# The second layer's shared expert: gates and ups as the two halves of one product of 128 columns

## The chip, the cores and the metric

The kernel runs on all 8 cores of one Trainium2 chip. Each core takes its own 1,024 of the 8,192 tokens; weights are copied to all cores and the cores exchange nothing. The metric is the device time of one execution in microseconds (us), taken as that of the slowest core; lower is better.

## The reference, cut to what matters

Two layers, each an attention and a mixture of experts, with a layer norm behind each of the four. The change touches only the second layer's mixture of experts. Its width is I = 64 per expert, where the model's width is 128:

```python
I = 64; E = 32; TOP_K = 8
logits = flat @ gate_w.T
scores = _sigmoid(logits)                 # then the best 4 of 8 groups, then the best 8 experts
def body(acc, expert):
    wg, wu, wd, w = expert                # wg, wu: (64, 128), wd: (128, 64)
    h = _silu(flat @ wg.T) * (flat @ wu.T)
    return acc + w[:, None] * (h @ wd.T), None
out, _ = scan(body, zeros, (expert_gate, expert_up, expert_down, combine.T))
shared = _silu(flat @ shared_gate_w.T) * (flat @ shared_up_w.T) @ shared_down_w.T
out = out + shared
```

## The kernel before, in words

**Tiles and phases.** Everything lies with features on the partitions and tokens along the free axis. A core's 1,024 tokens are two groups of 512. The experts' hidden units are cut into tiles of 128: 20 tiles in the first layer, 17 in the second. In the second layer tile 0 is the shared expert alone, 64 real units and 64 of zeros (`padded`), and each of the tiles 1 to 16 holds two routed experts. Four phases follow each other, (layer 0, group 0), (0, 1), (1, 0), (1, 1), and the tiles are numbered through: phase 2 begins with tile 40, phase 3 with tile 57. These two are the shared expert's tiles of the second layer.

**One tile.** TensorE makes the gates (part 0) and the ups (part 1), each by `three_pass`: three matmuls of 512 columns with weights and tokens split into a high and a low half (lines 320 to 322). ScalarE takes the tanh of half the gates into `hid` (line 968). VectorE makes the silu from it and the gates (line 1349, counted by `s_ready`) and then multiplies by the ups (counted by `h_ready`): line 1355 for a routed tile, line 1357, with the factor 0.5, for a shared one. GpSimd multiplies a routed tile by the experts' weights per token (line 1456), and TensorE adds the down product into `F_ACC`, one fp32 product that the trace shows as two matmuls (line 755), or three for some tiles.

**Banks.** Gates and ups lie in a ring of PSUM banks: 3 banks in phases 0 to 2, 6 banks in phase 3. Part r of tile t sits in bank (2t + r) mod the ring's length, so it waits until whoever had the bank before is read. In a ring of 3 or of 6 that rule is

```python
held = 2 * t + r - len(F_RINGS[i])
if held >= 0:
    pe.wait_ge((s_ready, h_ready)[held % 2], FIRST_TILE[i] + held // 2 + 1)
```

A bank that held gates is free once the silu is made, one that held ups once the product is made.

**Order.** Each engine's work is written as threads (generators), and a string per engine says whose next step comes: PE_ORDER, ACT_ORDER, DVE_ORDER, POOL_ORDER, SP_ORDER. Engines work strictly in that order. `F` is a half tile on TensorE (`up`) and a step of `hidden` on VectorE, `E` a down product, `u` and `v` the attention's values with the norm and the routing behind it, `D` the second group's attention, which begins with the norm behind phase 1. Around tile 40 and tile 57 the strings are (the shared tile's first step in brackets):

```python
PE:  ...EE[F]FFEFEEEEuFFDFFE...        # tile 40: gates, ups; then tile 41 gates, E, tile 41 ups
DVE: ...FuFu[F]uFFDFFDFFFF...          # silu 40, u = grouped_after, product 40, silu 41, D = norm
PE:  ...EE[F]FFFFFFEEvFFEEEFFN...      # tile 57: gates, ups; 58, 59, then tile 60 gates
DVE: ...FvFv[F]vFFFF...                # silu 57, v = grouped_after, product 57
```

The `u` or `v` on VectorE right behind the shared tile's silu is `grouped_after`, the second half of the routing of that phase: some twenty small operations that end with `cw`, the experts' weights. On TensorE the next `u` or `v` turns `cw` (line 469), ScalarE copies it (line 817), SyncE stores it and loads it back as rows for GpSimd (`cw_dram`, `row_w`). The four `E` after tile 41's ups are the last down products of phase 1; the norm of `D` (line 1032) needs them.

Of the kernel before, what the change touches and what calls it, by code (L numbers as in the profile page):

```python
# [32 lines left out]
ALU = mybir.AluOpType  # L33
ACT = mybir.ActivationFunctionType
# [3 lines left out]
P = 128  # L38
# [9 lines left out]
L1_E, L1_HID = 32, 64  # L48
# [12 lines left out]
PHASES = ((0, 0), (0, 1), (1, 0), (1, 1))  # L61
# [3 lines left out]
FIRST_TILE = (0, NT[0], 2 * NT[0], 2 * NT[0] + NT[1], 2 * NT[0] + 2 * NT[1])  # L65
FIRST_ROUTED = (0, ROUTED[0], 2 * ROUTED[0], 2 * ROUTED[0] + ROUTED[1])
ALL_TILES = FIRST_TILE[-1]
HELD, HELD_HI = 8, 2
# [31 lines left out]
def divided(n):  # L100

    i, t = phase_of(n)
    return t in THREE_PASS[i]


def order_of_down(layer):

    first = DIVIDED[layer]
    return first + tuple(t for t in range(NT[layer]) if t not in first)


def phase_of(n):

    i = max(k for k in range(len(PHASES)) if FIRST_TILE[k] <= n)
    return i, n - FIRST_TILE[i]
# [39 lines left out]
def build(nc, xT, w_l0, early, late, second, gate, bias0, w_ffn0, w_ffn1, w_dn0, w_dn1, w_l1, out):  # L155
    ctx = ExitStack()
    with ctx:
        def sb(name, shape, dt=F32):
            return ctx.enter_context(nc.sbuf_tensor(name, shape, dt))

        def sem(name):
            return ctx.enter_context(nc.semaphore(name))
# [3 lines left out]
        F_ACC = bank[3]  # L166
# [11 lines left out]
        ffn_dn = sb("ffn_dn0", [P, L0_TILES * P]), sb("ffn_dn1", [P, L1_TILES * P])  # L178
# [21 lines left out]
        bias0_sb, half, warm = sb("bias0_sb", [P, L0_E]), sb("half", [P, TILES]), sb("warm", [P, TILES])  # L200
# [5 lines left out]
        hid = sb("hid", [P, HELD, GT])  # L206
# [86 lines left out]
        gate_ready, up_ready, th_ready, s_ready = (sem(f"f_{n}") for n in ("gate", "up", "tanh", "silu"))  # L293
        hid_hi_ready, hid_lo_ready = sem("f_hidden_hi"), sem("f_hidden_lo")
        dn_hi_done, dn_split = sem("down_hi_done"), sem("down_split")
        h_ready, w_ready, last_weighted = sem("f_h"), sem("f_weighted"), sem("f_last_weighted")
# [18 lines left out]
        def cols(g):  # L315
            return slice(g * GT, (g + 1) * GT)
# [23 lines left out]
        def ffn(which, t, part):  # L340
            return which[:, t * TILE_W + part * P:t * TILE_W + (part + 1) * P]
# [13 lines left out]
        def f_bank(n, part):  # L355

            i, t = phase_of(n)
            return F_RINGS[i][(2 * t + part) % len(F_RINGS[i])]

        def down_cols(layer, t):  # L360
            k = order_of_down(layer).index(t)
            return slice(k * P, (k + 1) * P)

        def down_part(c):

            layer, k = divmod(c, len(DIVIDED[0]) // TILES)
            return layer, slice(k * GT, (k + 1) * GT), DIVIDED[layer][TILES * k:TILES * (k + 1)]

        def last_use(c):

            layer, _, mine = down_part(c)
            return max(FIRST_TILE[i] + t for i in (2 * layer, 2 * layer + 1) for t in THREE_PASS[i] if t in mine)

        def weighted(n):

            i, t = phase_of(n)
            t -= SHARED[PHASES[i][0]]
            return FIRST_ROUTED[i] + t + 1 if t >= 0 else None
# [66 lines left out]
        def _(pe):  # L445
# [255 lines left out]
            def up():  # L701
                for n in range(ALL_TILES):
                    i, t = phase_of(n)
                    layer, g = PHASES[i]
                    xh, xl = x_hi[:, cols(g)], x_lo[:, cols(g)]
                    for r in range(2):
                        if r == 0:
                            if t == 0:
                                pe.wait_ge(lo_ready[g], 4 if layer else 2)
                            if t == 1 and i == len(PHASES) - 1:  # L710
                                pe.wait_ge(rexp_ready, 2 * GROUPS)
                            pe.wait_ge(w_split, t // 2 + 1 + (N_W0 + N_WA if layer else 0))
                        held = 2 * t + r - len(F_RINGS[i])
                        if held >= 0:
                            pe.wait_ge((s_ready, h_ready)[held % 2], FIRST_TILE[i] + held // 2 + 1)
                        elif i:
                            pe.wait_ge(h_ready, FIRST_TILE[i])
                        three_pass(f_bank(n, r)[:], ffn(ffn_hi, t, r), ffn(ffn_lo, t, r), xh, xl)\
                            .then_inc((gate_ready, up_ready)[r], 1)
                        yield  # L720

            def down():
                for n in range(ALL_TILES):
                    i, t = phase_of(n)
                    if t == 0 and i == 0:
                        pe.wait_ge(cwT_ready, 1)
                    if t == 0 and i:
                        pe.wait_ge(y_ready, (NORM_F0, NORM_F1)[PHASES[i - 1][0]][PHASES[i - 1][1]] + 1 - GROUPS)
                    if t == 0:
                        pe.wait_ge(dn_loaded[PHASES[i][0]], 16)  # L730
                    if n == ALL_TILES - 1:
                        for k in range(2):
                            c = slice(k * SEQ, (k + 1) * SEQ)
                            pe.wait_ge(last_weighted, k + 1)
                            last = nc.tensor.matmul(F_ACC[:, c], ffn_dn[1][:, down_cols(1, t)], hid[:, n % HELD, c],
                                                    start=False, stop=k == 1, skip_group_check=True)
                            if k == 0:
                                yield
                        last.then_inc(down_done, 1)
                        yield  # L740
                        continue
                    layer = PHASES[i][0]
                    if divided(n):
                        k, m = sum(divided(j) for j in range(n)), down_cols(layer, t)
                        pe.wait_ge(dn_split, len(DIVIDED[0]) // TILES * layer + m.start // GT + 1)
                        pe.wait_ge(hid_lo_ready, k + 1)
                        three_pass(F_ACC[:], dn_hi[:, m], dn_lo[:, m], hid_hi[:, k % HELD_HI, :], hid_lo[:, k % HELD_HI, :],
                                   start=False, stop=False, skip_group_check=True).then_inc(down_done, 1)
                        yield
                        continue  # L750
                    if weighted(n):
                        pe.wait_ge(w_ready, weighted(n))
                    else:
                        pe.wait_ge(h_ready, n + 1)
                    nc.tensor.matmul(F_ACC[:], ffn_dn[layer][:, down_cols(layer, t)], hid[:, n % HELD, :],  # L755
                                     start=(t == 0), stop=(n == FIRST_TILE[i + 1] - 1),
                                     skip_group_check=True).then_inc(down_done, 1)
                    yield
# [28 lines left out]
        def _(act):  # L787
# [175 lines left out]
            def gates():  # L963
                for n in range(ALL_TILES):
                    act.wait_ge(gate_ready, n + 1)
                    if n >= HELD:
                        act.wait_ge(down_done, n - HELD + 1)
                    nc.scalar.activation(hid[:, n % HELD, :], f_bank(n, 0)[:], ACT.Tanh, scale=0.5).then_inc(th_ready, 1)  # L968
                    yield

            def high_halves():
# [55 lines left out]
        def _(dve):  # L1027
# [316 lines left out]

            def hidden():
                for n in range(ALL_TILES):
                    h = hid[:, n % HELD, :]
                    dve.wait_ge(th_ready, n + 1)
                    nc.vector.scalar_tensor_tensor(out=h, in0=h, scalar=1.0, in1=f_bank(n, 0)[:], op0=ALU.add,  # L1349
                                                   op1=ALU.mult).then_inc(s_ready, 1)  # L1350
                    yield
                    dve.wait_ge(s_ready, n + 1)
                    dve.wait_ge(up_ready, n + 1)
                    if weighted(n):
                        nc.vector.tensor_tensor(h, f_bank(n, 1)[:], h, ALU.mult).then_inc(h_ready, 1)  # L1355
                    else:
                        nc.vector.scalar_tensor_tensor(out=h, in0=f_bank(n, 1)[:], scalar=0.5, in1=h, op0=ALU.mult,
                                                       op1=ALU.mult).then_inc(h_ready, 1)
                    yield
                row = row_wait(dve, n)  # L1360
                dve.wait_ge(h_ready, n + 1)
                for k in range(2):
                    c = slice(k * SEQ, (k + 1) * SEQ)
                    nc.vector.tensor_tensor(h[:, c], h[:, c], row_w[:, row, c], ALU.mult).then_inc(last_weighted, 1)
                    yield
# [194 lines left out]
```

## Time and profile before

| | |
|---|---|
| timed runs, median (3 runs) | 327.15 us (326.87 to 327.2) |
| profiled execution, span of the slowest core (core 3) | 325.6 us |
| spans of the 8 cores | 322.9 to 325.6 us |
| TensorE busy in it | 312.5 us, 96% |
| VectorE, ScalarE, GpSimd busy | 235.1, 163.5, 168.0 us |
| mean granted TensorE clock, by core | 0.992 to 0.997 |

The span runs from the first to the last instruction of a core. No separate timing of the profiled execution is recorded; its span is 1.5 us under the median of the timed runs, and that is what lies around a span. Busy time is the union of an engine's instructions. A matmul's recorded length overlaps the next one's, so the distance between starts is its price in a stream.

### The profile page before, as it was taken

Reading aid. Unit: us, or ns where it says so; the run is one execution under the profiler, and the core shown is the slowest. Engines: PE = TensorE matmul, PEld = TensorE weight load, DVE = VectorE, ACT = ScalarE, POOL = GpSimd, SP = SyncE. Lnnn points to the kernel's source line nnn. Section 1 sums busy time; section 2 is a strip of 40 time slices with the busy share of each in tenths; the row PEclk is TensorE's granted clock in tenths of the full one; section 3 lists DMA queues with packets and bytes.
Section 4 is the critical chain, followed back from the end, with each engine's and each line's share of the span. In section 5 each row is a group of like instructions: output and inputs, shape, how many; then the busy total and the mean of one; then the engine's idle time right before and its main releaser. Section 6 shows DMA issues by size and latency. Waiting matters only on the chain.

```text
span 325.6 us, 5196 instructions; the slowest of 8 cores (322.9 to 325.6 us)
## 1 busy us (share of the span) xinstructions
PE 312.5 (96%) x1556; PEld 236.3 (73%) x1556; DVE 235.1 (72%) x672; ACT 163.5 (50%) x395; POOL 168.0 (52%) x181
## 2 busy tenths in 40 slices
PE   8889989999999999999999999999999999999991
PEld 8566976658777667888887676678888767666760
DVE  1798996969699779655573678787446367989973
ACT  3337374454355456667765342546766534325430
POOL 0034575655955458854465560584634545029941
PEclk9999999999999999999999999999999999999997
DMA  2690333491200822210000000486000000046701
GB/s 56 190 355 10 72 107 83 68 266 71 66 1 2 224 71 62 67 32 0 2 1 18 1 0 8 140 199 181 3 0 2 2 0 0 10 122 197 220 13 32
DMA packets 13151, 24.07 MB, mean 74 GB/s; under 512 B 2036, under 2 KB 3444, under 8 KB 12868
## 3 DMA queue, kind: packets, MB, share of 16 engines
q1 hardware_dynamic: 12708, 23.41, 25.5%
q10 hardware_dynamic: 416, 0.33, 0.5%
q8 instruction: 13, 0.21, 0.3%
q14 instruction: 14, 0.11, 0.1%
HBM read 23.05 MB, written 0.69 MB: 73 GB/s over the span
## 4 chain that ended last, share of the span: by engine, by line
PE 76%; DVE 11%; issue 4%; DMA 3%; ACT 2%; POOL 1%; DVEq 1%; POOLq 0%; ACTq 0%
PE bank L320 13%; PE bank L322 12%; PE bank L321 12%; PE bank L755 11%; PE bank L690 4%; PE bank L654 4%; PE bank L678 3%; PE bank L653 2%; PE bank L692 2%; PE bank L518 2%; DMA resid<-in_xT 2%; PE bank L580 2%; DMA raw<-in_w_l 2%; DVE scratch L1198 1%; DVE hid L1170 1%
## 5 line engine op out<-in xcount | busy, mean ns | idle before, releaser
L1456 POOL TENSOR_TENSOR hid<-hid,row_w 128x512 f32<-128x512 f32 x63 | 83.1, 1329 | 52.1 <-DVE hid L1355 34.2
L968 ACT ACTIVATE hid<-bank 128x512 f32<-128x512 f32 x74 | 44.2, 598 | 70.6 <-PE bank L322 48.8
L320 PE MATMUL bank<-x_hi,ffn_hi 128*128 128x512 f32 x148 | 70.0, 473 | 0.3 <-DVE hid L1355 0.3
L1349 DVE SCALAR_TENSOR_TENSOR hid<-hid,bank 128x512 f32<-128x512 f32 x74 | 50.4, 682 | 22.0 <-ACT hid L968 21.7
L322 PE MATMUL bank<-x_hi,ffn_lo 128*128 128x512 f32 x148 | 58.2, 393 | 0.0
L321 PE MATMUL bank<-x_lo,ffn_hi 128*128 128x512 f32 x148 | 58.0, 392 | 0.0
L755 PE MATMUL bank<-hid,ffn_dn 128*128 128x512 f32 x114 | 56.4, 594 | 0.0
L1355 DVE TENSOR_TENSOR hid<-bank,hid 128x512 f32<-128x512 f32 x64 | 44.0, 687 | 3.2 <-PE bank L322 1.8
L1444 POOL TENSOR_TENSOR scratch<-scratch 128x128 f32<-128x128 f32 x64 | 30.8, 507 | 27.9 <-DVE scratch L1331 27.8
L320 PEld LDWEIGHTS bank<-x_hi,ffn_hi 128*128 128x128 f32 x148 | 27.8, 188 | 14.9 <-issue 6.8
L321 PEld LDWEIGHTS bank<-x_lo,ffn_hi 128*128 128x128 f32 x148 | 27.9, 189 | 9.1 <-issue 5.3
L944 ACT ACTIVATE scratch<-scratch 128x128 f32<-128x128 f32 x64 | 28.4, 447 | 8.9 <-DVE scratch L1319 8.9
L322 PEld LDWEIGHTS bank<-x_hi,ffn_lo 128*128 128x128 f32 x148 | 27.8, 188 | 6.3
L1471 POOL TENSOR_TENSOR ffn_lo<-raw,ffn_hi 128x512 fp32r<-128x512 f32 (+1 forms) x19 | 24.3, 1284 | 11.4 <-ACT ffn_hi L999 11.3
L755 PEld LDWEIGHTS bank<-hid,ffn_dn 128*128 128x128 f32 x114 | 20.5, 189 | 9.2 <-issue 6.0
L1433 POOL TENSOR_TENSOR scratch<-scratch 128x512 f32<-128x512 f32 x8 | 10.1, 1273 | 27.8 <-ACT scratch L860 27.8
L1421 POOL TENSOR_TENSOR rstd<-var_eps,half 128x4 f32<-128x4 f32 x8 | 8.1, 1008 | 25.5 <-DVE var_eps L1048 25.5
L1317 DVE CUSTOM_DVE_ANT_0 scratch<-bank,l_sb 128x128 f32<-128x128 f32 x32 | 9.3, 290 | 15.7 <-PE bank L654 15.4
L955 ACT ACTIVATE scratch<-bank 128x384 f32<-128x384 f32 x32 | 15.5, 486 | 8.5 <-PE bank L678 7.4
L690 PE MATMUL bank<-scratch 128*128 128x256 f32 x64 | 19.2, 382 | 0.0
L654 PE MATMUL bank<-scratch 128*128 128x256 f32 x64 | 19.1, 380 | 0.0
L1371 DVE TENSOR_TENSOR hid_lo<-hid,hid_hi 128x512 fp32r<-128x512 f32 x16 | 17.4, 1088 | 1.2 <-ACT hid_hi L980 1.1
(202 smaller groups left out, 582.5 us busy)
## 6 DMA issues: line engine op xcount, KB each, us to landing
row_w<-cw_dram SPq DMA_DIRECT2D x64, 128.0 KB, 3.4
raw<-in_w_ffn SPq DMA_DIRECT2D x18, 256.0 KB, 2.7
row_w<-cw_dram SPq DMA_DIRECT2D x16, 256.0 KB, 7.2
ffn_dn<-in_w_dn SPq DMA_DIRECT2D x1, 1280.0 KB, 11.0
raw<-in_w_l SPq DMA_DIRECT2D x3, 384.0 KB, 8.4
ffn_dn<-in_w_dn SPq DMA_DIRECT2D x1, 1088.0 KB, 15.3
late_sb<-in_late SPq DMA_DIRECT2D x1, 696.0 KB, 6.1
resid<-in_xT SPq DMA_DIRECT2D x2, 256.0 KB, 5.0
```

The source lines that it names most:

```text
L320: nc.tensor.matmul(out_, w_hi, m_hi, start=start, stop=False, **more)
L321: nc.tensor.matmul(out_, w_hi, m_lo, start=False, stop=False, **more)
L322: return nc.tensor.matmul(out_, w_lo, m_hi, start=False, stop=stop, **more)
L654: nc.tensor.matmul(SCORE[:, P:SC], qT[:, h % 2, o + P:o + SEQ], kT[:, o:o + SEQ], start=True, stop=True)\
L690: nc.tensor.matmul(ATTN[:, o:o + SEQ], vw[:, 2 * qv, c], pT[:, v % 2, 0:SEQ], start=(v == 0), stop=False, skip_group_check=True)
L755: nc.tensor.matmul(F_ACC[:], ffn_dn[layer][:, down_cols(layer, t)], hid[:, n % HELD, :], start=(t == 0), stop=(n == FIRST_TILE[i + 1] - 1) ...
L944: last = nc.scalar.activation(prob[:, r, c], prob[:, r, c], ACT.Exp, scale=-1.0, bias=nm[:, r, b:b + 1], accum_out=rs[:, r, b:b + 1])
L968: nc.scalar.activation(hid[:, n % HELD, :], f_bank(n, 0)[:], ACT.Tanh, scale=0.5).then_inc(th_ready, 1)
L1349: nc.vector.scalar_tensor_tensor(out=h, in0=h, scalar=1.0, in1=f_bank(n, 0)[:], op0=ALU.add, op1=ALU.mult).then_inc(s_ready, 1)
L1355: nc.vector.tensor_tensor(h, f_bank(n, 1)[:], h, ALU.mult).then_inc(h_ready, 1)
L1444: last = nc.gpsimd.tensor_tensor(v, v, rr[:, p % HELD_P, b:b + 1].broadcast_to(v.shape), ALU.mult)
L1456: nc.gpsimd.tensor_tensor(h, h, row_w[:, row, :], ALU.mult).then_inc(w_ready, 1)
```

## The change

In the second layer's shared tile the weights are stacked: 64 columns of gates and 64 of ups in one block of 128. TensorE makes them in one product, with the gates on partitions 0 to 63 and the ups on 64 to 127 of the gates' bank. The ups' step stays in the order but is empty (`yield; continue`), for tiles 40 and 57. Tanh, silu, product and down product of these tiles work on 64 partitions instead of 128. The count of `up_ready` is corrected for the two steps that no longer count. The bank of the merged product is waited for by `h_ready` where it was `s_ready`. The order strings are not touched.

```diff
+def merged(n):
+    i, t = phase_of(n)
+    return PHASES[i][0] == 1 and t == 0
...
+        def ups_through(n):
+            return sum(not merged(k) for k in range(n + 1))
...
                             pe.wait_ge(w_split, t // 2 + 1 + (N_W0 + N_WA if layer else 0))
+                        elif merged(n):
+                            yield
+                            continue
                         held = 2 * t + r - len(F_RINGS[i])
                         if held >= 0:
-                            pe.wait_ge((s_ready, h_ready)[held % 2], FIRST_TILE[i] + held // 2 + 1)
+                            whole = held % 2 or merged(FIRST_TILE[i] + held // 2)
+                            pe.wait_ge(h_ready if whole else s_ready, FIRST_TILE[i] + held // 2 + 1)
...
-                    nc.tensor.matmul(F_ACC[:], ffn_dn[layer][:, down_cols(layer, t)], hid[:, n % HELD, :],
+                    k = slice(0, L1_HID if merged(n) else P)
+                    nc.tensor.matmul(F_ACC[:], ffn_dn[layer][k, down_cols(layer, t)], hid[k, n % HELD, :],
...
-                    nc.scalar.activation(hid[:, n % HELD, :], f_bank(n, 0)[:], ACT.Tanh, scale=0.5).then_inc(th_ready, 1)
+                    k = slice(0, L1_HID if merged(n) else P)
+                    nc.scalar.activation(hid[k, n % HELD, :], f_bank(n, 0)[k, :], ACT.Tanh, scale=0.5).then_inc(th_ready, 1)
...
-                    h = hid[:, n % HELD, :]
+                    half = merged(n)
+                    k = slice(0, L1_HID if half else P)
+                    h, ups = hid[k, n % HELD, :], f_bank(n, 0)[L1_HID:P, :] if half else f_bank(n, 1)[:]
...
-                    dve.wait_ge(up_ready, n + 1)
+                    dve.wait_ge(up_ready, ups_through(n))
...
-                        nc.vector.scalar_tensor_tensor(out=h, in0=f_bank(n, 1)[:], scalar=0.5, in1=h, op0=ALU.mult,
+                        nc.vector.scalar_tensor_tensor(out=h, in0=ups, scalar=0.5, in1=h, op0=ALU.mult,
...
-    a["w_ffn1"], a["w_dn1"] = tiles(1, (padded(g["L1_ffn_shared_gate_w"], 0), g["L1_ffn_expert_gate"]),
-                        (padded(g["L1_ffn_shared_up_w"], 0), g["L1_ffn_expert_up"]),
+    both = np.concatenate([g["L1_ffn_shared_gate_w"], g["L1_ffn_shared_up_w"]])
+    a["w_ffn1"], a["w_dn1"] = tiles(1, (both, g["L1_ffn_expert_gate"]), (both, g["L1_ffn_expert_up"]),
```

## Rows read from the trace of the kernel before

**Rows 1.** The page: busy time by engine, and the chain's shares by engine.
```profile
PE 312.5 (96%) x1556; PEld 236.3 (73%) x1556; DVE 235.1 (72%) x672; ACT 163.5 (50%) x395; POOL 168.0 (52%) x181
...
PE 76%; DVE 11%; issue 4%; DMA 3%; ACT 2%; POOL 1%; DVEq 1%; POOLq 0%; ACTq 0%
```
**Rows 2.** Groups by line and shape: busy, mean ns | idle before.
```profile
L1357 DVE SCALAR_TENSOR_TENSOR hid<-bank,hid 128x512 f32<-128x512 f32 x10 | 6.7, 669 | 0.3 <-PE bank L322 0.2
...
L817 ACT ACTIVATE cwT<-bank 32x512 f32<-32x512 f32 x2 | 1.2, 589 | 5.6 <-PE bank L469 5.6
...
L320 PE MATMUL bank<-x_hi,wl_hi 128*128 128x512 f32 x2 | 1.0, 502 | 0.0
L499 PE MATMUL bank<-ones 1*128 1x512 f32 x2 | 1.0, 494 | 0.0
```
**Rows 3.** TensorE in order of time (start, us), around tile 40.
```profile
194.23 0.40 PE L320 MATMUL bank<-x_hi,ffn_hi 128*128 128x512 f32 x1
...
194.93 0.39 PE L320 MATMUL bank<-x_hi,ffn_hi 128*128 128x512 f32 x1
...
195.62 1.02 PE L755 MATMUL bank<-hid,ffn_dn 128*128 128x512 f32 x2
196.32 0.55 PE L320 MATMUL bank<-x_hi,ffn_hi 128*128 128x512 f32 x1
```
**Rows 4.** VectorE in order of time, around tile 40.
```profile
195.58 0.69 DVE L1349 SCALAR_TENSOR_TENSOR hid<-hid,bank 128x512 f32<-128x512 f32 x1
...
199.82 0.68 DVE L1357 SCALAR_TENSOR_TENSOR hid<-bank,hid 128x512 f32<-128x512 f32 x1
```
**Rows 5.** The chain that ended last, in order of time, 196 to 212 us.
```profile
197.33 3.44 PE bank L755 x8
200.77 0.44 PE bank L469 x4
...
205.56 0.47 PE bank L320
206.04 0.23 PE bank L321
```
**Rows 6.** TensorE in order of time, around tile 57.
```profile
275.87 0.39 PE L320 MATMUL bank<-x_hi,ffn_hi 128*128 128x512 f32 x1
...
279.28 0.39 PE L320 MATMUL bank<-x_hi,ffn_hi 128*128 128x512 f32 x1
...
279.96 1.88 PE L755 MATMUL bank<-hid,ffn_dn 128*128 128x512 f32 x4
281.68 0.60 PE L469 MATMUL bank<-early_sb,cw 128*32 128x128 f32 x4
```
**Rows 7.** The chain that ended last, around tile 57.
```profile
277.05 0.69 DVE hid L1349
...
281.29 0.68 DVE hid L1357
...
283.35 7.23 issue
```
**Rows 8.** TensorE by stretch, core 6, then core 3: busy (x), granted clock, DMA.
```profile
316.00:317.00 1.00, 0.66 (x4) 1.00 0.00 0
317.00:318.00 1.00, 0.00 (x0) 0.97 0.00 0
...
319.00:320.00 1.00, 0.40 (x4) 1.00 0.00 0
322.00:323.00 1.00, 0.00 (x0) 0.51 0.00 0
```
**Rows 9.** The first matmuls (line 779) by stretch, core 6, then core 4.
```profile
4.00:5.00 1.00, 1.00 (x11) 1.00 (x11) 1.00 0.00 0
...
6.00:7.00 1.00, 1.00 (x7) 1.00 (x7) 1.00 0.01 2
7.00:8.00 1.00, 1.00 (x10) 1.00 (x10) 1.00 0.07 3
```

More of the change, by code:

```diff
@@ L1346, in hidden @@
                 for n in range(ALL_TILES):
-                    h = hid[:, n % HELD, :]
+                    half = merged(n)
+                    k = slice(0, L1_HID if half else P)
+                    h, ups = hid[k, n % HELD, :], f_bank(n, 0)[L1_HID:P, :] if half else f_bank(n, 1)[:]
                     dve.wait_ge(th_ready, n + 1)
-                    nc.vector.scalar_tensor_tensor(out=h, in0=h, scalar=1.0, in1=f_bank(n, 0)[:], op0=ALU.add,
+                    nc.vector.scalar_tensor_tensor(out=h, in0=h, scalar=1.0, in1=f_bank(n, 0)[k, :], op0=ALU.add,
                                                    op1=ALU.mult).then_inc(s_ready, 1)
@@ L1352, in hidden @@
                     dve.wait_ge(s_ready, n + 1)
-                    dve.wait_ge(up_ready, n + 1)
+                    dve.wait_ge(up_ready, ups_through(n))
                     if weighted(n):
-                        nc.vector.tensor_tensor(h, f_bank(n, 1)[:], h, ALU.mult).then_inc(h_ready, 1)
+                        nc.vector.tensor_tensor(h, ups, h, ALU.mult).then_inc(h_ready, 1)
                     else:
-                        nc.vector.scalar_tensor_tensor(out=h, in0=f_bank(n, 1)[:], scalar=0.5, in1=h, op0=ALU.mult,
+                        nc.vector.scalar_tensor_tensor(out=h, in0=ups, scalar=0.5, in1=h, op0=ALU.mult,
                                                        op1=ALU.mult).then_inc(h_ready, 1)
```

## The prediction

> **What bounds the kernel now.** I read the page first. TensorE is busy for 312.5 of 325.6 us and holds 76% of the chain that ended last; no other engine is busy above 72% [rows 1]. So TensorE's stream is the clock of this kernel: a matmul taken out there is worth its distance to the next one, and a wait put in there is paid in full unless something after it had slack. Then I wrote down which step of each order string is the shared tile's, and found it in TensorE's and VectorE's instructions in order of time. Around tile 40 TensorE's starts are: 194.23 tile 40's ups, 194.93 tile 41's gates, 195.62 a down product, 196.32 tile 41's ups [rows 3]. Around tile 57: 275.87 the ups of 57, 279.28 the gates of tile 60, 279.96 two down products, 281.68 the turn of the routing weights [rows 6]. The reader is to see that there is no hole in either stream, and how early, next to VectorE, these steps run. VectorE makes tile 40's silu at 195.58, then all of `grouped_after`, and only at 199.82 the product with the ups [rows 4]; for tile 57 the silu is at 277.05 and the product at 281.29 [rows 7]. Between silu and product lie 4.2 us, both times.
>
> **What is removed.** Three matmuls of 512 columns per phase, six in all. In a stream they cost the distance between starts: 194.93 - 194.23 = 0.70 us a half tile [rows 3], so 1.4 us at most in both phases. Whether any of it is gained depends on what TensorE waits for next.
>
> **What is halved in partitions.** Tanh, silu, product and down product keep their 512 columns. The rows say that fewer partitions buy nothing: a matmul of 512 columns with one row takes 494 ns, the same form with 128 rows 502; ScalarE's copy of 32x512 takes 589 ns [rows 2]. From both sides: nothing, or at most a tenth of a microsecond for all of them. I take 0. That VectorE reads its ups from other partitions than it writes is not shown by a row. Its ends are 0 and another 0.67 us per product, if the operation took twice its 669 ns [rows 2]; I take 0, as the form is that of line 1357 and only the partitions differ.
>
> **The wait that changes.** The merged bank holds the ups as well, so its next user waits for the product (`h_ready`) and no longer for the silu (`s_ready`). With a ring of 3 the next user of tile 40's bank is tile 41's ups (held = 0). With a ring of 6 the next user of tile 57's is tile 60's gates. Both stand ahead of other work in TensorE's order, and the products they now wait for stand behind `grouped_after` in VectorE's.
>
> *Tile 40.* Does removing the ups bring the product forward? No. Silu 40 comes at 195.58 because VectorE is in the first half of the routing until then, and `grouped_after` is VectorE's own work; the ups' end had no part in it. So the product still ends at 199.82 + 0.68 = 200.50 [rows 4]. TensorE runs tile 41's gates at 194.23, the down product at 194.93 and is through at 195.8; then it waits until about 200.6. A first matmul after a wait costs 0.47 instead of 0.23 [rows 5]. So tile 41's ups take 0.47 + 0.23 + 0.23 = 0.93 and end at 201.5, where before the next down products began at 197.33 [rows 5]. That is 4.2 us late; the 0.7 saved has gone into the wait. Queued behind it on TensorE are the last four down products of phase 1 (3.44 us), the turn of the routing weights, tile 42, the norm behind phase 1 [rows 5]. VectorE waits for those down products with its norm, GpSimd for the rows of weights that the turn leads to, through ScalarE, SyncE's store and loads. All of these hang on this one stream, so they move together. The first idle of TensorE after it in the chain is 0.1 to 0.3 us ahead of 205.56 [rows 5] and follows VectorE's norm, which has moved too. I find nothing behind that stays in place and could take the shift up. Bounds: 3.9 (if some tenths are caught up at the norm) to 4.3; I take 4.2.
>
> *Tile 57.* The ups go, everything from 276.56 on starts 0.69 earlier, and tile 59's ups end at 278.6. Tile 60's gates want the product 57, which ends at 281.29 + 0.68 = 281.97 [rows 7]. They start at 282.05 instead of 279.28 [rows 6] and, with the 0.24 for the first matmul, the down products begin at 283.0 instead of 279.96. That is 3.05 us late. Here the stream meets a second path: the turn at 281.68 [rows 6] leads to the store and the loads of the weights, for which the chain stands in `issue` for 7.23 us from 283.35 [rows 7]. The turn is behind the same two down products, so this path is late by the same 3.05. Bounds: 2.8 to 3.2.
>
> **The clock.** The stalls leave TensorE without work for 4.8 and 3.4 us. The stream of before has no such hole ahead of the kernel's end. There core 6's last matmul is at 316.7 and its granted clock falls (0.97, then half) before 318; core 3's is at 319.4 and the clock is down by 322 [rows 8]: 1.3 and 2.6 us of idle. So most cores should fall to 1.2 GHz in the first stall and some in the second. What that costs: the kernel's first matmuls, which begin at 1.05, run 7 in a microsecond and then 10 or 11; the step comes at 4 on core 6 and at 7 on core 4 [rows 9], which I read as the higher level coming back after 3 to 6 us of work. In that time 4/11 to, by the two levels, 1/2 of the work is lost: 1.1 to 3.0 us per fall, with nothing lost if the clock holds. The time reported is the slowest of eight cores, so I take 2.1 at the first stall, where nearly every core should fall. The second is shorter, and I take half of that, 1.0.
>
> The Trainium skill ("TensorE: Matmul & The Clock Gate", HAM oscillation) says that a burst of matmuls that follows a long enough wait starts at the half-rate clock, and that the loss is half the throttled time. The trace agrees at the kernel's end [rows 8] and, for the pace, roughly at its start [rows 9]. By the rule alone, with every core falling both times for 3 to 6 us, the two would lose 3.0 to 6.0 together, estimated, and the sum would be 337.4 to 340.4.
>
> **The sum.** 4.2 + 3.05 + 2.1 + 1.0 = 10.35 us. The profiled span becomes 325.6 + 10.35 = 336.0, and with the 1.5 us by which the median of the runs stands above the span, 337.5 us. (327.15 + 10.35.) The change makes the kernel some 3% slower.
>
> **The rivals.**
> 1. *Both stalls, and the clock holds, or falls only where little hangs on it.* 327.15 + 4.2 + 3.05 = 334.4. For it: the falls after 1.3 to 2.6 us follow a stretch that was thin already, and these stalls follow a full one. Against it: 4.8 us of idle is nearly twice the longer of the two. 15%.
> 2. *One stall is taken up.* If the second shift is absorbed (the rows' loads or the last phase had slack that I don't see), 327.15 + 4.2 and 0 to 3 for the clock: 331 to 334; if the first, less. For it: phase 3 waits for loads for long [rows 7]. Against it: those loads start only behind the turn. 6%.
> 3. *The other side: the saving comes through.* It needs the product ahead of the next user of the bank, that is, VectorE's product 40 done by 195.6 and product 57 by 278.6. Then six matmuls go for 1.4 us: 325.8. For it: TensorE is the bound. Against it: the rows have the products 4.9 and 3.4 us too late. 3%. The point from which it decides is one place: where VectorE's order has the product, before or behind `grouped_after`.
> 4. *No difference:* the two waits cost just what the matmuls give, 327.1; only if they ended some 4 us earlier than the rows have it. 2%.
>
> My own case has 74%. Its range is 335.0 (one fall on the slowest core, at the low price) to 341.0 (two at the high price: 327.15 + 7.25 + 6.0 = 340.4, and the upper bounds of the shifts). The range that should hold the time 8 times in 10 leaves out the upper tail beyond 340.5 and reaches down to rival 1: 333.8 to 340.5. A measurement of this kernel can tell about 0.2%, 0.65 us, from no change. Slower 0.95, same 0.02, faster 0.03.
>
> **What would show it.** In the profile of the changed kernel: line 320 idle ahead of tile 41's ups, released by VectorE's line 1357, for about 4.8 us; the same ahead of tile 60's gates for about 3.4 us; 146 matmuls of line 320's form in place of 148, and likewise of lines 321 and 322; `grouped_after` unchanged in place; the four down products at about 201.5 instead of 197.3; the granted clock under 1 in the slices of 195 to 206 and, on some cores, of 282 to 292; line 1357 and the tanh at their old lengths. The prediction is wrong if product 40 or 57 comes ahead of `grouped_after`, if TensorE's idle after 206 shrinks by what the stalls added, or if the clock stays at 1.00 on all cores (then it is rival 1).

## The result and the profile after

The changed kernel takes 338.75 us (median of 6 runs, 338.39 to 339.96) against 327.17 us for the kernel before in the same session; the ratio is 1.035, 95% interval [1.033, 1.037]. Six matmuls fewer cost 11.6 us. On two of the chips used further down, the four cores of one die ran at a lower granted clock than the other four in every kernel, the kernel before too; there the other die's four cores are compared.

The page of the profile after, with the lines that answer to [rows 1], and the granted clock in 40 slices (tenths of full speed):

```profile
span 337.1 us, 5184 instructions; the slowest of 8 cores (331.9 to 337.1 us)
PE 316.5 (94%) x1550; PEld 237.9 (71%) x1550; DVE 236.3 (70%) x672; ACT 163.0 (48%) x395; POOL 167.9 (50%) x181
...
PEclk9999999999999999999999978999999999799998
...
PE 77%; DVE 12%; issue 3%; ACT 2%; POOL 2%; DMA 1%; DVEq 1%; POOLq 0%; ACTq 0%
```

Six TensorE instructions are gone (1556 to 1550), and the clock has two dips where it had none. Two of TensorE's waits on the slowest core, core 5: in total, times, longest (us):

```profile
PE bank L326 <- DVE hid L1375: 8.2, 2, 4.7
...
PE bank L770 <- POOL hid L1474: 0.6, 1, 0.6
```

Two waits for line 1375, the product (line 1357 before), stand for 8.2 us where [rows 3] and [rows 6] had no hole. They are where the prediction put them. TensorE in order of time around tile 40, the answer to [rows 3]; in brackets the idle before and its releaser:

```profile
194.80 1.02 PE L770 MATMUL bank<-hid,ffn_dn 128*128 128x512 f32 x2
200.55 0.80 PE L326 MATMUL bank<-x_hi,ffn_hi 128*128 128x512 f32 x1 [4.73 <-DVE hid L1375]
201.14 0.63 PE L327 MATMUL bank<-x_lo,ffn_hi 128*128 128x512 f32 x1
...
201.99 5.17 PE L770 MATMUL bank<-hid,ffn_dn 128*128 128x512 f32 x8
207.00 0.60 PE L479 MATMUL bank<-early_sb,cw 128*32 128x128 f32 x4
```

And VectorE at the same place, the answer to [rows 4]:

```profile
195.45 0.68 DVE L1367 SCALAR_TENSOR_TENSOR hid<-hid,bank 64x512 f32<-64x512 f32 x1
...
199.80 0.69 DVE L1375 SCALAR_TENSOR_TENSOR hid<-bank,hid 64x512 f32<-64x512 f32 x1
```

The silu and the product stand where they stood; TensorE, which is done at 195.8, waits for the product until 200.55. The four down products behind it take 5.0 us where they took 3.44 [rows 5]: that is the clock. Around tile 57, the answer to [rows 6]:

```profile
285.50 0.39 PE L328 MATMUL bank<-x_hi,ffn_lo 128*128 128x512 f32 x1
289.39 0.47 PE L326 MATMUL bank<-x_hi,ffn_hi 128*128 128x512 f32 x1 [3.50 <-DVE hid L1375]
...
290.16 3.27 PE L770 MATMUL bank<-hid,ffn_dn 128*128 128x512 f32 x4
293.22 0.94 PE L479 MATMUL bank<-early_sb,cw 128*32 128x128 f32 x4
```

TensorE on core 5 by stretch: busy (instructions), then the granted clock, then what the DMA moved.

```profile
195.00:198.00 3.00, 0.82 (x2) 1.00 0.00 0
198.00:200.00 2.00, 0.00 (x0) 0.58 0.00 0
200.00:202.00 2.00, 1.45 (x4) 0.50 0.00 0
202.00:204.00 2.00, 2.00 (x4) 0.50 0.00 0
204.00:206.00 2.00, 2.00 (x4) 0.71 0.00 0
206.00:208.00 2.00, 2.00 (x10) 1.00 0.00 0
286.00:289.00 3.00, 0.00 (x0) 1.00 0.00 0
289.00:291.00 2.00, 1.61 (x5) 0.87 0.04 8
291.00:293.00 2.00, 2.00 (x3) 0.50 0.00 0
```

A granted clock of 0.50 is the lower of TensorE's two levels, 1.2 GHz instead of 2.4. In the first stall the clock fell on all eight cores, in the second on three (cores 1, 4 and 5). Those three are not equally slow, but the slowest two are among them; spans by core:

```profile
core 0: 331.9 us, clock 0.990
core 1: 336.3 us, clock 0.981
...
core 5: 337.1 us, clock 0.982
```

**The account.** Slowest core after (5) against slowest core before (3), by how much the same instruction comes later. The router's matmuls ahead of the first stall: 190.80 against 190.93, -0.13. The turn of the routing weights behind it: 207.00 against 200.60, 6.40, so the first stage cost 6.5 us. The router's matmuls of the next group: 279.71 against 272.56, 7.15, so 0.75 came in between. The second turn: 293.22 against 281.68, 11.54, so the second stage cost 4.4. At the last transposes it is 11.44, and the span is 11.5 longer.

### The profile page after: what moved, and what is told of

Same layout as the page of the kernel before. It is cut to its first block, busy times and chain, and to the rows that moved or that the text cites. A ratio compares the mean times of both kernels' runs of the same rounds, so it can differ in the third digit from the quotient of the medians.

```text
span 337.1 us, 5184 instructions; the slowest of 8 cores (331.9 to 337.1 us)
## 1 busy us (share of the span) xinstructions
PE 316.5 (94%) x1550; PEld 237.9 (71%) x1550; DVE 236.3 (70%) x672; ACT 163.0 (48%) x395; POOL 167.9 (50%) x181
## 4 chain that ended last, share of the span: by engine, by line
PE 77%; DVE 12%; issue 3%; ACT 2%; POOL 2%; DMA 1%; DVEq 1%; POOLq 0%; ACTq 0%
PE bank L326 13%; PE bank L770 12%; PE bank L328 12%; PE bank L327 12%; PE bank L700 4%; PE bank L664 4%; PE bank L688 3%; PE bank L663 2%; PE bank L794 2%; PE bank L702 2%; PE bank L528 2%; PE bank L590 2%; DMA raw<-in_w_l 1%; DVE scratch L1214 1%; DVE hid L1186 1%
## 5 line engine op out<-in xcount | busy, mean ns | idle before, releaser
L984 ACT ACTIVATE hid<-bank 128x512 f32<-128x512 f32 (+1 forms) x74 | 44.1, 598 | 76.5 <-PE bank L328 50.3
L326 PE MATMUL bank<-x_hi,ffn_hi 128*128 128x512 f32 x146 | 69.3, 475 | 8.3 <-DVE hid L1375 8.2
L1367 DVE SCALAR_TENSOR_TENSOR hid<-hid,bank 128x512 f32<-128x512 f32 (+1 forms) x74 | 50.5, 683 | 23.0 <-ACT hid L984 22.7
L770 PE MATMUL bank<-hid,ffn_dn 128*128 128x512 f32 (+1 forms) x114 | 59.5, 624 | 0.6 <-POOL hid L1474 0.6
L770 PEld LDWEIGHTS bank<-hid,ffn_dn 128*128 128x128 f32 (+1 forms) x114 | 21.4, 198 | 11.9 <-issue 8.0
```

The costliest lines, as they stand in the source:

```text
L326: nc.tensor.matmul(out_, w_hi, m_hi, start=start, stop=False, **more)
L770: nc.tensor.matmul(F_ACC[:], ffn_dn[layer][k, down_cols(layer, t)], hid[k, n % HELD, :], start=(t == 0), stop=(n == FIRST_TILE[i + 1] - 1) ...
L984: nc.scalar.activation(hid[k, n % HELD, :], f_bank(n, 0)[k, :], ACT.Tanh, scale=0.5).then_inc(th_ready, 1)
```

## The experiments

Where a result stands against 324.3 or 324.1 us, it is the mean span of four cores over all runs against that of the kernel before on the same four cores, plus or minus one standard error. A range that was expected for the slowest of eight cores is then compared by the difference to the kernel before.

**The wait alone.** Everything of the kernel before stays; only who may go on is changed:

```diff
-                            pe.wait_ge((s_ready, h_ready)[held % 2], FIRST_TILE[i] + held // 2 + 1)
+                            whole = held % 2 or (i >= 2 and held == 0)
+                            pe.wait_ge(h_ready if whole else s_ready, FIRST_TILE[i] + held // 2 + 1)
```

> The kernel before, with its two half-empty products, and one edit: tile 41's ups and tile 60's gates wait for the product of the shared tile (h_ready) where they waited for its silu (s_ready). Nothing is merged, no matmul is saved. Theory (the wait is the cost): TensorE stands from 196.5 to 200.6 and from 279.3 to 282.05, both stages come 4.2 and 3.05 us late, most cores fall to the lower clock in the first stall, fewer in the second; 336.5 to 339, some 338. Rival (the merged tile itself costs, by its halves on other partitions or its down product of 64 rows): 327.2 as before.

Measured: 333.2 against 324.3, +8.9 +-0.3 us. TensorE in order of time, core 3, around tile 40:

```profile
195.44 1.02 PE L756 MATMUL bank<-hid,ffn_dn 128*128 128x512 f32 x2
200.36 0.50 PE L320 MATMUL bank<-x_hi,ffn_hi 128*128 128x512 f32 x1 [3.90 <-DVE hid L1358]
```

The wait without the merge makes nine tenths of the loss of the merged kernel, whose eight cores stand at a mean of 334.4 us in its runs, 10.0 over the mean of the profiled run of before (324.4). What is left over, 1.1 us, fits the shorter stall: it begins 0.7 us later, since the ups are still made, and in the profiled run the clock stayed low on each of these four cores for one spell of 3.4 us, where three of the changed kernel's eight had 6.8 in the first stall; over all runs the mean granted clock is 0.989 here and 0.984 in the changed kernel. No run tests this remainder by itself. The rival that blames the merged tile for the loss falls. It was run once more on another chip:

> The kernel before with the wait alone changed, once more, on a chip where all eight cores may be compared. The undisturbed cores of the first time were 8.9 us longer than those of before; as the time of the slowest of eight: 336.5 to 338.5.

Measured: 333.1 against 324.1, +9.0 +-0.2. The time of the slowest of eight cores, which was forecast, was not obtained there either.

**The merge without the wait.** The ring of banks counts products made, so tile 41's ups take the bank that tile 40's ups have left. They, and tile 60's gates, no longer wait for the shared tile at all; every other wait is that of the kernel before:

```diff
-            return F_RINGS[i][(2 * t + part) % len(F_RINGS[i])]
+            return F_RINGS[i][slot(i, t, part) % len(F_RINGS[i])]
+        def slot(i, t, part):
+            return 2 * t + part - (i in (2, 3) and t > 0)
...
-                        held = 2 * t + r - len(F_RINGS[i])
+                        held = slot(i, t, r) - len(F_RINGS[i])
                         if held >= 0:
+                            if i in (2, 3) and held > 0:
+                                held += 1
```

> The changed kernel, with the ring of banks counted by products made: the ups of tile 41 go to the bank that the empty step left unused, and every later part one bank further, so every waiting part waits for what it waited for in the kernel before and nothing waits for tile 40's or 57's product earlier than there. The merged product and all its halves stay. Theory: no stall, no fall of the clock; the saved 0.7 us a phase is held up in part by VectorE's norm and the routing weights (cw at 199.9 and 281.4), so 325.8 to 327.0, some 326.4. Rival (merged tile costs by itself): 328 or more.

Measured: 324.0 against 324.3, -0.3 +-0.1. Repeated:

> The merged product with the ring counted by products made, once more on all eight cores. The undisturbed cores of the first time were 0.3 us shorter than those of before: 326.5 to 327.2, ratio 0.998 to 1.000.

Measured on the other chip: 323.9 against 324.1, -0.2 +-0.1. All the merged tile's operations are in this kernel, and it is not slower: the halves on other partitions cost nothing that counts. But only 0.3 of the 1.4 us come out. The saved time stands ahead of the next wait for VectorE. In phase 3 that is the wait for the routing weights (TensorE's waits, core 0):

```profile
PE bank L483 <- DVE cw L1157: 0.3, 1, 0.3
```

In phase 2 it is the wait of tile 42's gates for product 40, which stands behind `grouped_after` as before (TensorE in order of time, core 0):

```profile
199.25 0.47 PE L326 MATMUL bank<-x_hi,ffn_hi 128*128 128x512 f32 x1 [0.20 <-DVE hid L1381]
```

At the turn, just ahead of these gates, the core is 0.65 us ahead of core 0 of the kernel before, counted from the router's matmuls; at the gates it is 0.2.

**One stall of the two.** The same edit in phase 2 alone, `i in (2,)`.

> The changed kernel with the ring counted by products made in phase 2 alone, so the first stall goes and the second, ahead of tile 60's gates, stays. Theory (the stalls add up, each its shift and its share of the clock): 0.3 gained in phase 2, 3.05 lost in phase 3, and 0 to 2 for the clock on the cores on which it falls there: 330 to 332, some 331. Rival (the second stall is hidden by the loads of the weights' rows): 327.

Measured, all eight cores: 331.8 us (4 runs), ratio 1.0125, [1.0102, 1.0149], +4.5 us over the 327.35 of before; within the range, at its upper end. In the profiled run the second turn comes 4.3 us later than before on core 4 relative to the router's matmuls of its group, 3.05 of shift and 1.3 of clock. The clock fell on six of the eight cores. On the two where it held, cores 2 and 3, the turn comes 3.05 us later, which is the shift alone; on core 6, one of the two slowest, 5.4 us later, of which the clock has 2.3. The stall is not hidden by the loads of the rows. TensorE's wait, core 4:

```profile
PE bank L326 <- DVE hid L1381: 3.7, 2, 3.5
```

The changed kernel was run beside it:

> The changed kernel as it is, beside the others on the same chip: 1.035 times the kernel before, some 338.7; with the clock down on every core in the first stall and on a part of them in the second.

Measured: 336.9 and 338.8 us (2 runs). The clock fell on all eight cores in the first stall and on three in the second, as in the first profile. On the slowest of them, core 2, the first stage cost 6.5 us and the second 5.4.

**The clock.** To part the shift from the clock, TensorE gets work that nobody needs while it would wait: 18 matmuls of 128 columns ahead of tile 41's ups, 13 ahead of tile 60's gates.

```diff
-    ...FFFEFEEEEuFF...        ...EEFFFFFFFEEv...
+    ...FFFE(18 w)FEEEEuFF...  ...EEFFFFFF(13 w)FEEv...
```

> The changed kernel, with 18 idle-time matmuls of 128 columns ahead of tile 41's ups and 13 ahead of tile 60's gates, into a bank that nobody reads. The stalls stay (the wait for the product is the same), but TensorE has work in them. Theory (what exceeds the two shifts of 4.2 and 3.05 us is the granted clock): the clock stays at 1.00 until the end on all cores, and the time is 327.2 + 7.25 = 334.4, 334 to 335. Rival (the rest is not the clock but contention or a later wait): 338 to 339.

Measured: 331.8 against 324.3, +7.5 +-0.3. TensorE in order of time around tile 40, core 0, and then the stretches around both places (busy time and instructions of PE, its weight loads, VectorE, ScalarE and GpSimd, then the granted clock):

```profile
194.91 4.18 PE L789 MATMUL bank<-z_sb 128*128 128x128 f32 x36
199.80 0.50 PE L326 MATMUL bank<-x_hi,ffn_hi 128*128 128x512 f32 x1 [0.72 <-DVE hid L1375]
...
200.60 3.59 PE L770 MATMUL bank<-hid,ffn_dn 128*128 128x512 f32 x8
```

```profile
195.00:206.00 11.00, 10.28 (x60) 7.61 (x59) 6.18 (x29) 1.19 (x2) 0.00 (x0) 1.00 0.01 1
281.00:292.00 11.00, 10.43 (x54) 7.39 (x52) 8.22 (x29) 2.38 (x4) 0.00 (x0) 1.00 0.03 6
```

The wait for the product is still there, the clock stays at 1.00, the down products take 3.4 us again, and on this core the two stages cost 4.3 and 3.05 us. In the profiled run it stays so on all four cores; in two of the five other runs one of the four stood lower (0.988 and 0.989, spans of 334.7 and 335.5 us), so the forecast that it would hold on every core was not met in full. Against the changed kernel's mean of +10.0 the clock is worth 2.5 us on an average core; on the slowest core it had 2.3 and 1.3 us, 3.6 in all (worked out in the next section). It was run again:

> The changed kernel with work in its two stalls, once more on all eight cores. Shifts alone, the clock at 1.00 until the end: the undisturbed cores of the first time were 7.5 us longer than those of before, so 334.5 to 335.3; if the clock had no part in the slowest core's time, 338.5.

Measured on the four cores of that chip: 332.1 against 324.1, +8.0 +-0.2. That puts the clock's worth at 2.0 us. One of them, core 5, was at the lower clock from 215.5 to 218.9 in the profiled run, behind the place that was filled (below), which the forecast had excluded.

**The place in VectorE's order.** The changed kernel with `F F u` for `F u F` and `F F v` for `F v F`: the product right behind the silu, ahead of `grouped_after`.

> The changed kernel with VectorE's order alone altered: product 40 and product 57 stand ahead of grouped_after, right behind the silu. Theory: product 40 ends at 196.9 instead of 200.5, so tile 41's ups wait 1.1 us instead of 4.8 and are 0.55 us behind the kernel before; product 57 ends at 278.3, before TensorE wants the bank, but grouped_after is 0.6 later and holds the turn of the weights by 0.35. No fall of the clock. 327.2 + 0.9 = 328.1, 327.2 to 328.8. Rival (the order of VectorE is not what decides): 335 or more.

Measured: 325.5 against 324.3, +1.2 +-0.15; forecast +0.9. TensorE, core 3:

```profile
195.82 0.50 PE L326 MATMUL bank<-x_hi,ffn_hi 128*128 128x512 f32 x1 [1.09 <-DVE hid L1375]
...
281.65 0.61 PE L479 MATMUL bank<-early_sb,cw 128*32 128x128 f32 x4 [0.90 <-DVE cw L1151]
```

A wait of 1.1 us where there were 4.7, none ahead of tile 60's gates, and no fall of the clock around either place: moving one instruction of VectorE, once in each phase, takes 8.8 of the 10 us away. The rest is that wait and the routing weights, which come some 0.6 us later since the product now stands ahead of them.

**Two orders that use the gain.** Both start from the ring counted by products. The larger edit:

```diff
-DVE ...FuFFDFFD...   ...FvF...     PE ...uFFD...   ...FEEvFFEEE...
+DVE ...uFFDFFDF...   ...vFF...     PE ...uFDF...   ...FEEvEEEFF...
```

> The ring counted by products made in both phases, and the orders altered so that the saved matmuls are not spent in the next wait: VectorE does grouped_after ahead of the shared tile's silu, and norm's sum ahead of silu 41; TensorE turns the weights and does the last down products of phase 2 ahead of tile 60's ups, and the norm's transposes ahead of tile 42's ups. Theory: the routing weights come 0.6 us earlier in both phases, and the stream gains up to 0.7 a phase: 325.0 to 326.6, some 325.8. Rival (the second layer's start is bound elsewhere, by VectorE in all): no better than the kernel before, 327.2.

Measured: 1.0022, [1.0005, 1.0038], 328.2 us (9 runs) against 327.35: slower by 0.8 us where 1.4 faster was forecast, a miss. VectorE (first fence) and TensorE (second) in order of time, core 0:

```profile
201.69 0.88 DVE L1061 BATCH_NORM_STATS2 stats<-bank 128x6 f32<-128x128 f32 x4
...
203.25 0.68 DVE L1373 SCALAR_TENSOR_TENSOR hid<-hid,bank 128x512 f32<-128x512 f32 x1
```

```profile
203.98 0.51 PE L326 MATMUL bank<-x_hi,ffn_hi 128*128 128x512 f32 x1 [1.12 <-DVE hid L1373]
```

The statistics of the norm, 1.6 us of VectorE, now stand ahead of silu 42, and TensorE waits 1.1 us for that silu. It is the same mistake as the change's, on a smaller scale, and I had not looked for it. The smaller edit leaves the norm where it was, on both engines, and is otherwise the same:

```diff
-DVE ...FuF...   ...FvF...     PE ...FEEvFFEEE...
+DVE ...uFF...   ...vFF...     PE ...FEEvEEEFF...
```

> The same with a smaller edit of the orders: grouped_after ahead of the shared tile's silu in both phases, and the last down products of phase 2 ahead of tile 60's ups; the norm behind phase 1 stays where it was. Theory: most of the gain in phase 3, less in phase 2; 325.5 to 327.0, some 326.1. It tells what the norm's place is worth beside the run above.

Measured: 0.9969, [0.9957, 0.9981], 326.4 us (9 runs) against 327.35. It beats both kernels. With the ring corrected nothing needs the shared tile's silu early, so the routing can go first; nearly a full microsecond of the 1.4 comes out.

## Why the prediction was right, and where its sizes were off

- *The stalls.* Forecast 4.8 and 3.4 us of idle, released by VectorE's product; measured 4.73 and 3.50. Their cost as shifts, 4.2 and 3.05, came out in the filled kernel as 4.3 and 3.05, and as 7.5 to 8.0 in the mean span for both against 7.25. That the wait is the cause, not the merged tile, is shown by the first two experiments; that VectorE's order decides, by the one that moves the product ahead of `grouped_after`.
  The changed kernel itself parts the shift from the clock: on the five cores whose clock held in the second stall, the way from the router's matmuls to the second turn took 12.2 us where it took 9.1 before, and that is the shift of 3.05.
- *The saving.* The prediction gave all of it to the wait. So it was; and without the wait only 0.3 of 1.4 us comes out, because each saved half tile stands ahead of a wait for VectorE.
- *Fewer partitions.* Taken as free on rows of other operations. The merged forms themselves, after:

```profile
L770 PE MATMUL bank<-hid,ffn_dn 128*128 128x512 f32 x110 | 57.3, 624 | 0.6 <-POOL hid L1474 0.6
...
L770 PE MATMUL bank<-hid,ffn_dn 64*128 64x512 f32 x4 | 2.2, 641 | 0.0
L1375 DVE SCALAR_TENSOR_TENSOR hid<-bank,hid 64x512 f32<-64x512 f32 x2 | 1.4, 693 | 0.1
```

  The mean of 624 ns has matmuls at the lower clock in it. With the clock at 1.00, in the kernel of the second experiment, it is 594 against the same 641, so 64 rows were not cheaper, and at most 0.05 us a matmul dearer. The product takes 693 against the 669 of [rows 2]: the read from other partitions costs at most 0.03 us. Both are small, and that kernel as a whole was not slower.
- *The clock at the first stall.* Forecast 2.1 us on the slowest core; measured 6.5 less 4.2, so 2.3. The spell lasted 4.6 us beyond the return of work (to 205.2, where 3 to 6 had been read from [rows 9]), and a matmul of 512 columns came every 0.43 us in it and every 0.23 outside. The Trainium skill ("TensorE: Matmul & The Clock Gate", HAM oscillation) puts the loss at half the throttled time; half of 4.6 is 2.3, so the trace agrees, and the 4/11 read from the kernel's first small matmuls was too low an end. The granted clock in [rows 9] reads 1.00 throughout, so the slow pace there is not shown to be the lower level.
- *The clock at the second stall.* Forecast 1.0, as half of a fall; measured 4.4 less 3.05, so 1.3, on a core on which it did fall. That this is near the forecast is in part luck: core 1 of the same run lost 2.3 there, and so did core 2, the slowest, in the second profile of this kernel. The time is that of the slowest of eight cores, and three of eight fell, so it should have been counted as a whole fall on the slowest core.
- *"Nothing behind takes it up, they move together."* The term that was put at nothing: 0.75 us more came in between the stages on core 5, the largest single miss of that profile. 0.6 of it is TensorE's wait at 215.88 for GpSimd's weighting (the second line of TensorE's waits above), and GpSimd had itself waited for its rows of weights:

```profile
214.55 1.28 POOL L1474 TENSOR_TENSOR hid<-hid,row_w 128x512 f32<-128x512 f32 x1 [1.89 <-DMA row_w<-cw_dram]
```

  The other seven cores show nothing of the kind: their way from the first turn to the next router's matmuls is 71.6 to 72.0 us, before it is 71.6 to 72.1 on all eight. Why the rows came late on this core stays open. Behind phase 3, 0.1 was given back.

The sum was 10.35; these terms add to 4.2 + 2.3 + 0.75 + 3.05 + 1.3 - 0.1 = 11.5, less the 0.13 by which core 5 was ahead at the start of the account, 11.4; the median rose by 11.6. So the path, the waits and the shifts came out; the misses lie in the clock and between the stages, and all but the last 0.1 on the same side. The rivals: the clock did not hold; no stall was taken up, and one alone costs 4.5; the saving did not come through as built, but does, in small, when the next user of the bank is another.

## What to carry to other kernels

Merging two results into one buffer ties the buffer to the later of their two readers; before merging, look up who wants the buffer next and where the later reader stands in its engine's order, since one bank of a ring can be worth more than the matmuls saved. When an operation disappears, recount the ring, so that its empty place is used and not skipped. And price a new idle gap on TensorE twice, once as the shift and once as the lower clock behind it, on the slowest core.

## What was not expected of the hardware

The clock may fall after work has come back: on core 5 the second stall ended at 289.39, and the lower clock began at 290.5 and held until 293.9, over the down products that the whole core waited for. So the work behind this gap did not begin at the lower clock, as the rule that the prediction cites has it; here the measurement decides. And a long stall isn't needed: in the second profile of the filled kernel, core 5 fell at 215.5 behind 1.77 us of idle in one piece, up to 215.04, in which a down product waited for GpSimd, with hardly any idle in the 12 us before it (TensorE by stretch):

```profile
212.00:214.00 2.00, 1.25 (x5) 1.00 0.74 207
214.00:216.00 2.00, 0.96 (x2) 0.87 0.77 226
216.00:218.00 2.00, 2.00 (x7) 0.50 0.57 172
```

Matmuls of 128 columns that nobody reads kept the clock up through both stalls on the four compared cores of both profiles, and in most of the other runs, for 2.0 to 2.5 us of gain on the mean core; as a cure it is worth less than the bank.
